# Last stage of a fused graph network: mixing on halves of the array, node-order products, one round less of depth

## The diff under test

- `mix` becomes `upper` and `lower`. The masked copies lie in the order strictly lower, strictly upper, diagonal, as six blocks of 64 columns. Products of input nodes 0 to 63 run on one half of the array's rows, those of nodes 64 to 127 on the other; block pairs that are zero for a half are left out, so each half handles 256 columns of a batch instead of 384. Halves of different batches alternate.
- `sums` uses the mixed features of a batch as the stationary side and the weights as the moving one, 128 columns at a time, twelve products a group. Its result has nodes on partitions, so `back` and ScalarE's `sums` copy go.
- The bias is added to the residual by GpSimd (`add_bias`, 128x512 float32), into a buffer of its own (`rest_f`).
- `sums` writes to two banks in turn (1 and 6).
- In a VectorE round the order is `add_third`, `norm_third`, `add_fourth`; `add_fourth` treats the group of three rounds before, not four. The last group leaves after 32 + 3 rounds. The orders of ScalarE and TensorE change accordingly.

```diff
--- before.py
+++ after.py
@@ -277,7 +277,6 @@
 
         c = Area(consts)
         ident = c.take(P)
-        out_bias = c.take(1)
         lstm_bias = c.take(SKIPS * 4)
         bias_parts = c.take(2 * SKIPS * 4)
         minus_half = c.take(2 * LB)
@@ -340,11 +339,12 @@
 
         kept_r = Area(sb("kept_rounded", 4 * GC + 2 * 2 * P, F32R))
         w1_r = pair(kept_r, 2 * P)
-        assert kept_r.whole.shape[1] + 14 * P <= (LANES - 1) * 4 * LC
-        kept = Area(sb("kept_scratch", 14 * P + GROUPS * 18))
+        assert kept_r.whole.shape[1] + 15 * P <= (LANES - 1) * 4 * LC
+        kept = Area(sb("kept_scratch", 15 * P + GROUPS * 18))
         raw2 = {"w1": kept.take(2 * P), "w2": kept.take(2 * P), "w3": kept.take(3 * P), "hatT": kept.take(P),
                 "adjk": kept.take(3 * P)}
         nadj, nadjT, diag = kept.take(P), kept.take(P), kept.take(P)
+        out_bias = kept.take(P)
         splits2 = [("w1", w1_r)]
         bn1_stats = kept.take(GROUPS * 2 * 6)
         bn2_stats = kept.take(GROUPS * 6)
@@ -364,10 +364,11 @@
         mid.close()
 
 
-        f3 = Area(sb("late_scratch", 21 * GC))
+        f3 = Area(sb("late_scratch", 24 * GC))
         first_all = sb("first_all", B * P)
         mix_f = [f3.take(GB * 3 * P) for _ in range(2)]
-        z_f, oT_f = f3.take(GC), f3.take(GC)
+        z_f = f3.take(GC)
+        rest_f = [f3.take(GC) for _ in range(4)]
         y3 = [f3.take(GC) for _ in range(2)]
         y4 = [f3.take(GC) for _ in range(2)]
         x3_f = [f3.take(GC) for _ in range(4)]
@@ -556,7 +557,8 @@
         z_scaled, z_turned, y3_made, y4_made = sem("z_scaled"), sem("z_turned"), sem("y3_made"), sem("y4_made")
         late_work, late_var, late_rstd, shift4 = sem("late_work"), sem("late_var"), sem("late_rstd"), sem("shift4")
         x3_kept, mixed, mixes_kept = sem("x3_kept"), sem("mixed"), sem("mixes_kept")
-        w3_sums, w3_kept, o_turned = sem("w3_sums"), sem("w3_kept"), sem("o_turned")
+        w3_sums, biased = sem("w3_sums"), sem("biased")
+        upper_mixed = sem("upper_mixed")
         x2_stored, x2_loaded = sem("x2_stored"), [sem(f"x2_loaded_{u}") for u in range(2)]
         out_ready, out_stored = sem("out_ready"), [sem(f"out_stored_{u}") for u in range(2)]
 
@@ -578,6 +580,12 @@
             if isinstance(g, int):
                 return first_all[:, g * GC:(g + 1) * GC]
             return first_all[:, bass.ds(g * GC, GC)]
+
+        NB = P // 2
+
+        def every_other(ap, first):
+
+            return ap.rearrange("q (n t) -> q n t", t=NB)[:, first:first + 3:2, :]
 
         def batches_of(unit):
             return slice(unit * LB, (unit + 1) * LB)
@@ -626,7 +634,7 @@
                 sp.wait_ge(gate_sums[lane], units_of(lane) * NGATE)
             for dst, src in ((raw2["w1"], W1T), (raw2["w2"], W2T), (raw2["w3"], W3), (nadj, adj), (nadjT, adjT)):
                 sp.dma_start(dst, src).then_inc(late_weights_in, 16)
-            sp.dma_start(out_bias, bias3.unsqueeze(1)).then_inc(late_weights_in, 16)
+            sp.dma_start(out_bias, bias3.unsqueeze(0).broadcast_to([P, P])).then_inc(late_weights_in, 16)
             for j, v in enumerate((b1, g1, be1)):
                 sp.dma_start(bn_cols[:, 2 * j:2 * j + 2], v).then_inc(late_weights_in, 16)
             for j, v in enumerate((b2, g2, be2)):
@@ -710,8 +718,9 @@
             def mix_masks():
                 pool.wait_ge(late_weights_in, 16 * LATE)
                 for k, (comp, sign) in enumerate(((ALU.is_equal, 1), (ALU.is_gt, 1), (ALU.is_gt, -1))):
-                    nc.gpsimd.affine_select(out=raw2["adjk"][:, k * P:(k + 1) * P], in_=nadjT, compare_op=comp, fill=0.0,
-                                            base=0, pattern=[[-sign, P]], channel_multiplier=sign).then_inc(adjk_made, 1)
+                    nc.gpsimd.affine_select(out=raw2["adjk"][:, (2 - k) * P:(3 - k) * P], in_=nadjT, compare_op=comp,
+                                            fill=0.0, base=0, pattern=[[-sign, P]], channel_multiplier=sign)\
+                      .then_inc(adjk_made, 1)
 
 
 
@@ -766,11 +775,11 @@
             def do(what, part, g, place):
 
                 pool.wait_ge(late_var, g + 1)
-                wait_if(pool, out_ready, g - 5)
+                wait_if(pool, out_ready, g - 4)
                 wait_if(pool, x3_kept, min(g - 1, GROUPS) if isinstance(g, int) else g - 1)
                 _, _, _, mean, var, rstd = late_cols(place % 2)
                 lo = GB if isinstance(g, int) and g >= GROUPS else 0
-                hi = GB if isinstance(g, int) and g < 4 else 2 * GB
+                hi = GB if isinstance(g, int) and g < 3 else 2 * GB
                 nc.gpsimd.tensor_tensor(rstd[:, lo:hi], var[:, lo:hi], minus_half[:, lo:hi], ALU.pow)\
                   .then_inc(late_rstd, 1)
                 pool.wait_ge(late_rstd, g + 1)
@@ -780,13 +789,24 @@
                     nc.gpsimd.tensor_tensor(shift_cols[:, (place % 2) * GB:(place % 2) * GB + GB],
                                             mean[:, GB:2 * GB], rstd[:, GB:2 * GB], ALU.mult).then_inc(shift4, 1)
 
+            def add_bias(g, place):
+                pool.wait_ge(x3_kept, g + 1)
+                wait_if(pool, y4_made, g - 3)
+                nc.gpsimd.tensor_tensor(by_batch(rest_f[place], GB), by_batch(x3_f[place], GB),
+                                        out_bias.unsqueeze(1).broadcast_to([P, GB, P]), ALU.add).then_inc(biased, 1)
+
             for head in range(8):
                 do("rstds", 0, head, head % 4)
+                if head:
+                    add_bias(head - 1, (head - 1) % 4)
             with pool.Fori(2, GROUPS // 4) as i:
                 for at in range(4):
                     do("rstds", 0, i * 4 + at, at)
-            for head in range(GROUPS, GROUPS + 4):
+                    add_bias(i * 4 + (at - 1), (at - 1) % 4)
+            for head in range(GROUPS, GROUPS + 3):
                 do("rstds", 0, head, head % 4)
+                if head == GROUPS:
+                    add_bias(GROUPS - 1, (GROUPS - 1) % 4)
 
 
         @block.scalar
@@ -941,23 +961,18 @@
                     wait_if(act, w3_sums, g - 1)
                     at = part * 3 * P
                     copy(mix_f[place % 2][:, at:at + 3 * P], banks[:, 2 + part, 0:3 * P]).then_inc(mixes_kept, 1)
-                if what == "sums":
-                    act.wait_ge(w3_sums, g + 1)
-                    wait_if(act, o_turned, g)
-                    nc.scalar.activation(oT_f, banks[:, 1, :], ACT.Identity, bias=out_bias).then_inc(w3_kept, 1)
                 if what == "norm":
-                    act.wait_ge(shift4, g + 5)
+                    act.wait_ge(shift4, g + 4)
                     wait_if(act, out_stored[place % 2], (g - place % 2) * 8)
-                    _, _, _, _, _, rstd = late_cols(place % 2)
+                    _, _, _, _, _, rstd = late_cols((place + 1) % 2)
                     for b in range(GB):
-                        at = (place % 2) * GB + b
+                        at = ((place + 1) % 2) * GB + b
                         ins = nc.scalar.activation(o_f[place % 2][:, b * P:(b + 1) * P],
                                                    y4[place % 2][:, b * P:(b + 1) * P], ACT.Identity,
                                                    bias=shift_cols[:, at:at + 1], scale=rstd[:, GB + b:GB + b + 1])
                     ins.then_inc(out_ready, 1)
 
-            late_groups(act, [("norm", 0, 6), ("sums", 0, 4), ("scaled", 0, 0), ("mixed", 0, 3), ("mixed", 1, 3), ("mixed", 2, 3),
-                              ("mixed", 3, 3)], do)
+            late_groups(act, [("scaled", 0, 0), ("norm", 0, 5), ("mixed", 0, 3), ("mixed", 1, 3), ("mixed", 2, 3), ("mixed", 3, 3)], do)
 
 
         @block.vector
@@ -1241,10 +1256,12 @@
                 return ins
 
             def add_fourth(g, place):
-                st = late_cols(place % 2)[0]
-                dve.wait_ge(o_turned, g + 1)
+                st = late_cols((place + 1) % 2)[0]
+                dve.wait_ge(w3_sums, g + 1)
+                dve.wait_ge(biased, g + 1)
                 wait_if(dve, out_ready, g - 1)
-                nc.vector.tensor_tensor(y4[place % 2], banks[:, 6, :], x3_f[place], ALU.add).then_inc(y4_made, 1)
+                nc.vector.tensor_tensor(y4[place % 2], banks[:, (1, 6)[place % 2], :], rest_f[place], ALU.add)\
+                  .then_inc(y4_made, 1)
                 dve.wait_ge(y4_made, g + 1)
                 for b in range(GB):
                     ins = nc.vector.bn_stats(st[:, GB + b, :], y4[place % 2][:, b * P:(b + 1) * P])
@@ -1253,7 +1270,7 @@
             def norm_third(g, place):
                 _, _, _, mean, _, rstd = late_cols(place % 2)
                 dve.wait_ge(late_rstd, g + 1)
-                wait_if(dve, y4_made, g - 3)
+                wait_if(dve, biased, g - 3)
                 wait_if(dve, mixed, (g - 3) * GB)
                 for b in range(GB):
                     ins = nc.vector.tensor_scalar(x3_f[place][:, b * P:(b + 1) * P],
```

(51 more changed lines are left out.)

## The program it belongs to

```python
def _L3_gnn_ref(x, W, adj, bias):            # x is the output of the third layer norm
    adj_0 = jnp.diag(jnp.diagonal(adj))
    adj_1 = jnp.triu(adj, k=1)
    adj_2 = jnp.tril(adj, k=-1)
    h = jnp.einsum('bjf,kfo->kbjo', x, W)
    out = jnp.einsum('ij,bjo->bio', adj_0, h[0]) + jnp.einsum('ij,bjo->bio', adj_1, h[1]) + jnp.einsum('ij,bjo->bio', adj_2, h[2])
    return out + bias[None, None, :]
...
x = _layernorm(x + _L2_gnn_ref(...), axis=-1)
x = _layernorm(x + _L3_gnn_ref(x, L3_gnn_W, adj, L3_gnn_bias), axis=-1)
```

## Baseline

| what | value |
|---|---|
| median of three executions | 1316.7 us (1314.85 to 1319.64) |
| the profiled execution, its span | 1315.01 us, 1313.3 us |
| granted TensorE clock, whole span; 1200 to 1290 us | 0.978; 1.00 |
| busy from 1200 to 1290 us (90 us of the last stage) | PE 89.86, DVE 71.18, ACT 69.28, POOL 27.58 us |
| one VectorE round near 1230 us: `norm_third` (L1259 x4) | 1.10 us |
| the same: `add_fourth` (L1247, then L1250 x4) | 0.69 and 0.87 us |
| the same: `add_third` (L1236, then L1240 x4) | 0.67 and 0.87 us |
| the same: small operations of `statistics`, L1215 to L1228 | 0.89 us from first start to last end |
| ACT means, 1170 to 1290 us: L947 (`sums`) | 687 ns, once a round |
| ACT means, same stretch: L795 (`mixed`), L954 (`norm`) | 489 and 483 ns, four times a round each |
| GpSimd add of 128x512 float32 in the attention stage (L738) | 1291 ns |

### One profiled run, no edit

One profiled execution on the slowest core, in us unless ns is written; L12 is line 12 of the kernel. 1 busy time (PEld: TensorE's weight loads), 2 busy tenths in 40 slices (PEclk: granted clock), 3 DMA queues, 4 the chain that ended last, 5 costly groups with the idle time before them and its releaser, 6 DMA issues. The chain is left out here.

```text
span 1313.3 us, 27129 instructions
## 1 busy us (share of the span) xinstructions
PE 1239.9 (94%) x9076; PEld 987.4 (75%) x9076; DVE 1029.2 (78%) x2412; ACT 979.2 (75%) x1905; POOL 324.9 (25%) x618
## 2 busy tenths in 40 slices
PE   7999999999999999998678999999999697999997
PEld 6799989989998998897656777777777333555553
DVE  3778777878787787777567999999999577778784
ACT  5876787687668768775357999999998584777776
POOL 0111121112112121211113443344443101232322
PEclk9999999999999999999898999999999797999999
DMA  3000100100010010001000000000000001222221
GB/s 129 1 1 17 33 1 1 33 17 1 17 33 1 1 33 16 1 1 35 1 1 18 26 25 24 24 31 25 24 24 25 32 0 26 72 87 85 91 80 57
DMA packets 19997, 37.80 MB, mean 29 GB/s; under 512 B 3408, under 2 KB 5328, under 8 KB 19792
## 3 DMA queue, kind: packets, MB, share of 16 engines
q1 hardware_dynamic: 19920, 36.80, 8.6%
HBM read 20.01 MB, written 16.78 MB: 28 GB/s over the span
## 5 line engine op out<-in xcount | busy, mean ns | idle before, releaser
L839 ACT ACTIVATE early_scratch<-banks,consts 128x256 f32<-128x256 f32 (+2 forms) x624 | 310.5, 566 | 107.2 <-PE banks L410 103.9
L408 PE MATMUL banks<-early_rounded 128*128 128x256 f32 (+2 forms) x1040 | 344.2, 331 | 20.3 <-DVE early_rounded L1040 17.5
L410 PE MATMUL banks<-early_rounded 128*128 128x256 f32 (+2 forms) x1040 | 339.2, 326 | 0.0
L409 PE MATMUL banks<-early_rounded 128*128 128x256 f32 (+2 forms) x1040 | 339.1, 326 | 0.0
L408 PEld LDWEIGHTS banks<-early_rounded 128*128 128x128 f32 x1040 | 198.1, 190 | 38.0 <-issue 13.5
L410 PEld LDWEIGHTS banks<-early_rounded 128*128 128x128 f32 x1040 | 197.9, 190 | 13.1
L695 POOL CAST early_rounded<-early_scratch 128x336 fp32r<-128x336 f32 (+2 forms) x160 | 92.3, 587 | 466.3 <-DVE early_scratch L1035 466.3
L409 PEld LDWEIGHTS banks<-early_rounded 128*128 128x128 f32 x1040 | 197.9, 190 | 12.0
L795 ACT ACTIVATE attention_scratch<-banks 128x512 f32<-128x512 f32 x256 | 139.1, 604 | 31.0 <-PE banks L1456 18.6
L846 ACT ACTIVATE early_scratch<-early_scratch 128x336 f32<-128x336 f32 (+2 forms) x176 | 87.7, 517 | 47.3 <-DVE early_scratch L1026 32.4
L1035 DVE TENSOR_TENSOR early_scratch<-early_scratch 128x336 f32<-128x336 f32 (+2 forms) x176 | 95.5, 553 | 31.6 <-ACT early_scratch L846 28.0
(11 more groups left out here) (157 smaller groups left out, 2304.8 us busy)
## 6 DMA issues: line engine op xcount, KB each, us to landing
early_scratch<-in_x_dram SPq DMA_DIRECT2D x16, 512.0 KB, 3.6
x_away<-attention_scratch SPq DMA_DIRECT2D x32, 256.0 KB, 2.0
late_scratch<-x_away SPq DMA_DIRECT2D x32, 256.0 KB, 2.7
out_dram<-late_scratch SPq DMA_DIRECT2D x32, 256.0 KB, 2.0
x_all<-in_WihT_dram SPq DMA_DIRECT2D x1, 1024.0 KB, 8.4
x_all<-in_WhhT_dram SPq DMA_DIRECT2D x1, 768.0 KB, 9.9
wqkv<-in_Wqkv_dram SPq DMA_DIRECT2D x1, 192.0 KB, 7.0
kept_scratch<-in_W_dram SPq DMA_DIRECT2D x1, 192.0 KB, 2.4
```

The lines of the kernel that those rows point to most:

```text
L408: pe.matmul(out, wt[0], mv[0], start=start, stop=False)
L409: pe.matmul(out, wt[1], mv[0], start=False, stop=False)
L410: return pe.matmul(out, wt[0], mv[1], start=False, stop=stop)
L839: nc.scalar.activation(gate_f[lane][gate][:, 0:cols], bank(bank_set("lstm", n, unit), gate)[:, 0:cols], ACT.Tanh if gate == G else ACT.Sig ...
```

## Forecast, written ahead of the run

TensorE's 6.04 us round would fall to 5.3 us of work, with another loop closing at 5.4; taking 5.5 a round, 31 x 0.54 = 16.7 us plus some 3 us come off 1316.7: about 1297 us, between 1287 and 1310.

## Timing with the edit

Run time went up by 0.86%.

The changed kernel takes 1327.6 us (median of five, 1327.3 to 1330.5) against 1316.8 us before: the ratio is 1.0086, 95% interval 1.0072 to 1.0100. The prediction was 1297 us, within 1287 to 1310, so it had the wrong sign. In the profiled executions the span went from 1313.3 to 1325.6 us. The first "third sum" of the last stage (VectorE's residual add of the third layer, once a round) starts at 1102.4 us (1103.1 before), so the whole difference lies behind it.

The account below looks back on a forecast made before the run.

Parts of the forecast that it names:

- TensorE alone set the pace before, 6.04 us a round: Last stage, kernel before: the chain of waits is only TensorE's four parts, 2.58 + 2.58 + 0.44 + 0.44 us.
- GpSimd's new add fits beside the power: Last stage, GpSimd: the new bias add, about 1.29 us, finds room beside the power.
- the predicted loop of 5.4 us: Last stage, each round: power 1.85 us after statistics, normalising 1.10, fourth sum and statistics 0.69 + 0.87, small operations 0.89.
- the third sum ahead of the fourth exposes the power: VectorE's last-stage order: normalising waits for GpSimd's power, ending 1.85 us after the statistics, which the fourth sum used to hide.
- half-array products save 0.4 us a round (2.58 to 2.2 us): TensorE's mixing, last stage: 32 half-array records overlap, ideally 1.7 us; with filling and draining of two blocks, 2.2.
- the few tenths of the prediction: TensorE, last stage: the first mixing product waits a few tenths of a us for ScalarE's drain of the same bank.
- The weight products in node order: TensorE, last stage: 24 records of 128 columns take 2.67 us a round, 0.09 more than before.
- The round that the last group no longer passes: End of the last stage: one round fewer for the last group saves some 3 us.
- The clock: Changed kernel: no fall of the clock was expected.
- The named way to the slower side: TensorE's mixing: halves hardly overlap, mixing 3.55 us, round 6.66, time about 1333 us; chance of slower 0.06.

## Review

### Why the prediction was wrong

**Main cause.** The kernel became slower, 1327.6 us against 1316.8, because GpSimd's new bias add ran at the same time as VectorE's normalising and held it up by about a microsecond in each round; with the add issued behind the normalising the kernel took 1312.6 us. The forecast of 1297 us had a second fault, in the price of the half-array products, which kept even that kernel outside the stated range of 1287 to 1310; with the mixing on the whole array as well it took 1303.1 us.

**That TensorE alone set the pace before, 6.04 us a round: right.** Its four parts followed one another without a gap.

**That GpSimd's new add fits beside the power: this step failed, and it is the main cause of the loss.** The prediction counted GpSimd's own time alone: the add of about 1.29 us has room there beside the power of -0.5. In one round of the changed kernel the add ran from 1226.91 to 1228.18 us, and VectorE's normalising, which began at 1227.04, stood still until it ended: one of the four operations lasted up to 1356 ns instead of 334. That put the add into the loop of VectorE and GpSimd. From the end of the power to the end of the normalising (1226.67 to 1229.03 us) it now takes 2.36 us instead of some 1.15 (1.10 for the four operations and a short start, an estimate), which makes the predicted loop of 5.4 us one of 6.6; 6.61 was measured as the mean of twelve rounds, above the 6.03 of before. With the add issued after the normalising, and nothing else changed, the kernel took 1312.6 us instead of 1327.6; without the add, which leaves the bias out of the result, 1310.7 us. With the mixing put back on the whole array but the collision kept it took 1327.7 us, so TensorE's work was not what cost time.

The Trainium skill, in "SBUF — State Buffer", section "Who interferes with whom", states this rule: VectorE and GpSimd share a pair of SBUF ports as an exclusive lock, `tensor_scalar` can enter a mode that takes it, and whoever issues first has it for the whole instruction. The trace agrees that one stands still until the other is done: the held normalising operation ended 0.08 to 0.09 us behind the add in all 29 rounds from 1122 us on. It does not bear out the order as the records show it: in 10 of these rounds the add's record begins ahead of that of the held operation, by 0.07 to 0.23 us, but in the other 19 the held operation's begins first, by up to 0.10 us. The measurement decides: a record that begins a tenth of a microsecond earlier does not show who has the ports. The same section says that a VectorE instruction with at most one input in SBUF, outside those modes, does not contend; the trace agrees here too, since the fourth sum (one input in PSUM) and its statistics kept their 0.69 and 0.87 us beside the moved add.

**That the third sum ahead of the fourth exposes the power: right in kind.** In the changed kernel the normalising waited 0.27 to 0.40 us for the power in three rounds of four, and the loop of VectorE and GpSimd did become the limit, but the loop had one member more. The order was not a free choice either: with the fourth sum first at this depth the kernel took 1443.9 us, since the engines then wait for each other in turn.

**That half-array products save 0.4 us a round (2.58 to 2.2 us): the second failed term, hidden in the changed kernel behind the collision.** Taken as right, it would have given TensorE 5.3 us of work a round; with the add moved and the transposes between the two blocks it was 5.84 us. The products do overlap in pairs, and a block of 16 takes 1.19 us, so the 2.2 us was 0.18 too low for the blocks themselves (2 x 1.19 = 2.38). Left out was what a block costs its neighbours: the first product of a block adds 0.30 us to the chain where full-array products stand 0.11 apart, the weight products behind a block take 2.88 instead of 2.68 us, the transposes 0.59 instead of 0.44. In a round that is 2.38 + 0.20 + 0.15 = 2.73 us against 2.58 on the whole array. As the change orders them, the weight products stand behind the transposes and keep their 2.68 us, but a wait for a bank's drain lengthens the two blocks to 2.68 us; that wait, about 0.3 us, is the few tenths of the prediction. The Trainium skill, in "TensorEngine Tiling (Array Packing)", section "Key Properties", states that a change of tiling mode drains TensorE; the trace agrees in so far as entering and leaving a block cost the times above; the drain itself is not recorded. With the add moved, the kernel took 1312.6 us with the halves, 1308.3 us with the transposes between their blocks, and 1303.1 us without halves.

**The smaller terms.** The weight products in node order: 2.67 us predicted, 2.68 measured. The round that the last group no longer passes: 3 us predicted; from the last third sum to the end it was 28.9 us before and 27.8 after, 1.1 us (26.6 with the add moved, 2.3 us). The clock: no fall predicted, and the granted clock stayed at 1.00 from 1140 to 1280 us.

**The named way to the slower side was the wrong one.** It was that the halves hardly overlap, with a mixing of 3.55 us and about 1333 us in all. The time came near to that (1327.6 us) for another reason. The collision could have been asked for: the table of before had an add of the same size on GpSimd, and the change puts it right behind the power whose end also releases the normalising, so that from 1122 us on both start within a quarter of a microsecond of each other in every round. The price of leaving a block could have been read too: four transposes took 0.44 us behind full-array products in the last stage of the kernel before, and 0.59 us behind products on small tiles in its attention stage.

### What to carry to other kernels

When work moves to GpSimd, ask which VectorE operation it will run beside, not only whether GpSimd has time: two operations released by the same event meet in every round. Issuing the add one wait later, beside the fourth sum and its statistics, took its cost out of the stage. It is not free beside everything: in two early rounds it met a small VectorE product with both inputs in SBUF, which then took 1.18 us instead of 0.17. Products on parts of the array save time inside a block, but each block has to win back the change into it and out of it; blocks of 16 half-array records, in between full-array work, did not.

### What the runs showed of the hardware that was not expected

- Entering a block of half-array products costs about 0.2 us (0.30 us in the chain for the first record, against 0.11), and the full-array work behind them 0.15 us (four transposes, 0.59 against 0.44) to 0.20 us (24 products, 2.88 against 2.68).
- The collision is all or nothing: one `tensor_scalar` waits out the rest of a 1.27 us add, and the three behind it run at their usual 334 ns. Which record begins first does not tell who is held: a normalising operation that began up to 0.10 us ahead of the add was held in 19 of 29 rounds. In four rounds it began 0.19 to 0.20 us ahead; then it ran its usual 0.35 us, and the next one was held.
- A `scalar_tensor_tensor` of only 128x4 elements with both inputs in SBUF took 1.18 us beside the add, against a median of 0.17.
- In the kernel with the fourth sum first, TensorE was idle for 3 us from 1234.4 us on, and in the 3.3 us of work behind that the granted clock was 0.51, the lower of its two levels; a block of half-array products took 2.24 us there instead of 1.19. From 1140 to 1280 us its granted clock was 0.83, in the changed kernel 1.00.
